# Score products and stack transfers as single steps, and a new order of all engines, in a two-layer cross-attention kernel

## What was changed

The step of thread A that made all products of a score tile is cut in single products (`score`), followed by the step in which VectorE reduces them; the step of thread E becomes two (`score_t`) and the exponential. The step that issued all stack transfers of a split is cut in one per part and side, and the loads of later weights become steps of their own. For the first split alone, VectorE makes the second and third part instead of GpSimd. The cast of the identity and the mask `keep` move from VectorE's preamble to the step `weights`. Each K step holds one product of ones, not two, and there are 36 of them, not 23. The order strings of all engines are new.

```diff
+def stack_steps(kind, b):
+    return ([("stack", kind, b, j, side) for j in range(3) for side in "qk"
+             if not (side == "q" and kind == "pc" or side == "k" and (kind == "qs" or (kind, b) == ("ps", 0)))]
+            + ([("rest", 0)] if (kind, b) == ("ps", 0) else [("rest", 1)] if (kind, b) == ("ps", 2) else []))
...
+def products(t):
+    return QT if UNITS[t // UNIT][0] == "self" else 1
...
-EXPS = [("exp", n) for n in range(TILES)]
+STREAM = [x for ring in RING for x in ([("score", ring[1], i) for i in range(products(ring[1]))] if ring[0] == "max" else [])
+          + [ring] + ([("neg", ring[1] // UNIT)] if ring[0] == "max" and ring[1] % UNIT == UNIT - 1 else [])]
+EXPS = [x for n in range(TILES) for x in (("score_t", n, 0), ("score_t", n, 1), ("exp", n))]
...
-WARM = 23
+WARM = 36
...
     "SP": (
-        "CDCGDGDDCGDGDGCCGCCCLLYZ"
+        "CCDCCGGDGDDGDDDDCDDDDDDGGGCCCGDDDDDDDCCGCDCCCCCCCCCCCCLYLZG"
     ),
...
     "PE": (
-        "KKKKKKKKKKKKCKKCKKGGCKGKGCKDKKKKGGDGDAAGAADAADAADAEAEAGAEEADEAAEWAEEWAAWEAEWEEGAWEEWGAEEDAAGWAGWADCA"
...
+        "KKKKKKKKKKCKKKCKGKKKKGKCKGKKKKKDKKKKGKKKKKKGDGCAAAAGDAAAAKGAADAAAADAAADAAEEEEAAGAAEEEEADEAEAAEAEWEAA"
...
@@ SP
-            def stack(kind, b):
+            def stack(kind, b, j, side):
...
-                for j in range(3):
-                    if j == 0:
-                        sp.wait_ge(first_made[c], n + 1)
-                    else:
-                        sp.wait_ge(part_made[c], 2 * n + j)
...
+                if j == 0:
+                    sp.wait_ge(first_made[c], n + 1)
+                else:
+                    sp.wait_ge(part_made[c], 2 * n + j)
+                for m in range(PRODUCTS):
+                    if side == "q" and Q_PART[m] == j:
+                        sp.dma_start(q_stack[u][m:P:STEP, slot, :, :], src[:, j, 0:TQ]).then_inc(stacked[kind], 16)
+                    if side == "k" and K_PART[m] == j:
...
@@ GpSimd
             def split(kind, b):
+                if (kind, b) == ("ps", 0):
+                    return
...
@@ VectorE, preamble
-            dve.wait_ge(const_loaded, 16)
-            nc.vector.tensor_copy(ident16[:, :], ident).then_inc(ident_set, 1)
...
             def ctx_weights(_):
+                dve.wait_ge(const_loaded, 16)
+                nc.vector.tensor_copy(ident16[:, :], ident).then_inc(ident_set, 1)
...
@@ VectorE, split
+                if (kind, b) == ("ps", 0):
+                    dve.wait_ge(less_made[c], 1)
+                    nc.vector.tensor_copy(part[kind][:, 1, :], rest[c][:, :]).then_inc(part_made[c], 1)
+                    dve.wait_ge(part_made[c], 1)
+                    nc.vector.tensor_tensor(part[kind][:, 2, :], rest[c][:, :], part[kind][:, 1, :], ALU.subtract)\
+                        .then_inc(part_made[c], 1)
...
@@ TensorE
-                for _ in range(2):
-                    mm(ps[:, 4, 0:TQ], ones16[:, 0:P], ones16[:, :], start=True, stop=True)
+                mm(ps[:, 4, 0:TQ], ones16[:, 0:P], ones16[:, :], start=True, stop=True)
...
-            def exp_scores(n):
+            def score_t(n, kt):
...
-                for kt in range(2):
-                    key = P * (2 * p + kt)
...
+                key = P * (2 * p + kt)
+                last = mm(ps[:, 2 + n % 2, kt * TQ:(kt + 1) * TQ], k_stack[u][half(h), b % 2, h // 2, key:key + P],
+                          q_stack[u][half(h), b % 2, h // 2, :], start=True, stop=True)
+                if kt == 1:
+                    last.then_inc(scores_t, 1)
...
-            def max_scores(n):
+            def score(t, i):
...
+                qt, width = (i, TQ) if u == "self" else (p, TC)
+                last = mm(ps[:, at % 2, i * width:(i + 1) * width],
+                          q_stack[u][half(h), b % 2, h // 2, qt * P:(qt + 1) * P],
+                          k_stack[u][half(h), b % 2, h // 2, :], start=True, stop=True)
+                if i == products(t) - 1:
+                    last.then_inc(ring_made, 1)
```

More of the change, by code:

```diff
@@ L134, in phase_steps @@
         return (norm_steps("in", b) + [("load", "x", b + 1), ("affine", "in", b), ("proj", kind, b), ("split", kind, b),
-                ("stack", kind, b)] + [("first_keys", j) for j in range(3) if b == 0] + [("v", "self", b)])
+                *stack_steps(kind, b)] + [("first_keys", j) for j in range(3) if b == 0] + [("v", "self", b)])
     if kind == "pc":
-        return (([("weights", 0)] if b == 0 else []) + [("proj", kind, b), ("split", kind, b), ("stack", kind, b), ("v", "cross", b)])
+        return (([("weights", 0)] if b == 0 else []) + [("proj", kind, b), ("split", kind, b), *stack_steps(kind, b), ("v", "cross", b)])
     if kind == "cn":
@@ L143, in phase_steps @@
         return (attended_steps("self", b) + norm_steps("mid", b)
-                + [("affine", "mid", b), ("proj", kind, b), ("split", kind, b), ("stack", kind, b)])
+                + [("affine", "mid", b), ("proj", kind, b), ("split", kind, b), *stack_steps(kind, b)])
     return (attended_steps("cross", b) + norm_steps("out", b)
             + [("affine", "out", b), ("up", 0, b), ("up", 1, b), ("down", b)])
-STREAM = [x for ring in RING for x in [ring] + ([("neg", ring[1] // UNIT)] if ring[0] == "max" and ring[1] % UNIT == UNIT - 1 else [])]
-EXPS = [("exp", n) for n in range(TILES)]
+def products(t):
[3 more added lines that the diff above has]
+EXPS = [x for n in range(TILES) for x in (("score_t", n, 0), ("score_t", n, 1), ("exp", n))]
 WEIGHTED = [x for n, (u, b, g, p) in enumerate(UNITS)
@@ L200 @@
     "SP": (
-        "CDCGDGDDCGDGDGCCGCCCLLYZ"
+        "CCDCCGGDGDDGDDDDCDDDDDDGGGCCCGDDDDDDDCCGCDCCCCCCCCCCCCLYLZG"
     ),
     "POOL": (
-        "CGADAAADAAACAGDAAAAACAAAAAAAAAAAAACAACAAAAAAACAAACAAAAAAAAAA"
+        "GCADAAADAAGACAADAAACAAAAAAAAAAAAAACAACAAAAAAACAAACAAAAAAAAAA"
     ),
     "ACT": (
-        "CCGGCGCGCCDGDGDDDGCDEEEGEEEWEEWEEEEGDWEEGEEGWDGDCDCEEGEECWEEDECGEEEGWEEEEWGEEWGCCGCEEGEEEGDECEEEEGEW"
-        "EEEGEEEGEWEEGEEEGEEEWEEGEEEEGEEWEEEEEECEEWECGEWECEEWECEEWCEEEECELECEECEEWELCEEELCEELWEELEEEEELEWEEEE"
@@ L209 @@
-        "CEELEEWEELCEWEEECEWEECEEECWEECWEECEELCEEEECLWCEELLEECLELEECELEEEWELEEEELEWEEEEEEEELWELEECEELEEEECWEE"
-        "CEEEECEEEWECLLEEEEWEELEEEEEELWLCYYCCYCCYYLYZLZYYZLLLZZZLZZLYYLLYYZYYZYZZZZYZYZZ"
+        "CCGGCGCGDCCGDGDGDDCDEEEEGEEWEEDGWEEEEGWEEEEDWGDGCDCEEGEECDEECWEGEGEEWEEEEEWEGWCGCGCEEGEEGEEEECEEGEEW"
+        "GEEEEEEGEWEGEEEEEGEWEEDGEEEEGEEWEEEEWECEEECWEECEEWEECGEEWCEEEECELECEECEEWELCEEELECEWELELEEELECEEWEEE"
+        "EEELEEWEELEWCEEECEEWCEEEECEWECEEWCEEEELCEECLCWEELEECELLELECELEEEWEEELEELWEEEEEEEEELWEELEEEECLEEECWEE"
@@ L211 @@
+        "CEEEECEEWEECLEELEEWEELEEEEEELWLCYYCCYCYCYLYZLZYYZLZLZZLLZZLYYLLYYZYYZYZZZZYZYZZ"
     ),
     "DVE": (
[L213 to L216, removed]
@@ L217 @@
-        "LZZZZLZLYYZYYLYZZZZYZ"
+        "CCGCGGGDDAAADAAAAAAADADAAAAAWAADAWACAAWGAAAWAAAGDAADAGAACCAACAAWAACDAAWAAAAWAAAAWAAAAAGAAAACCAAGAAAC"
+        "AAAAAWAAAAAAAAAAWAAGAAAAAAAAWAAGAAAAAAWAAAAAACAWAAAAAWAACCAWAAAAAWAACAAAAAACALAACAACWAACLAALAALAAAAA"
+        "CAWAAAAAWLAAAAAAALAAWAALAALCAAWAALAACCWALAAAAWAAALCAAAACWALAAALAALCLLAAALAAWACACAAACAALAAAAWAAAALAAA"
+        "AALWAAALLAALAALAAAAAAWLAACALAALAAWAACACAAAAAAAAWCALWLWLLCYLYCCLYYLLCLYLZLLYZLYZZYYYZYZYZLZZYYZYYZLYZ"
+        "LZZZZZLLYYZYZYYZZLYZZ"
@@ L225 @@
-        "WLLAECAECLALEEAAWCAEAELAALEAEWAEAELAWEAAEWAALAEAEALEAAWAEEAWAELEEAAWALAAEELLEAAEWALWAEAELCEAAEWACAEA"
-        "ECAEAEWEEAWCEAAEWAEAELLACEAEAWAEAECAWEEACEEAWWEELEELWEELEEWWLWLCYYCYLCYCLCYLCYLCYLZYZZYYZLYLYZLZYZLZ"
-        "YZYZLZLZYLZLZYZYLYYZLYZZYZZYZYZYZLZYYZZZ"
+        "KKKKKKKKKKCKKKCKGKKKKGKCKGKKKKKDKKKKGKKKKKKGDGCAAAAGDAAAAKGAADAAAADAAADAAEEEEAAGAAEEEEADEAEAAEAEWEAA"
+        "EAEAEWGAWEAAEEEWEEEEGAWEEAEAEAWAEEEEADAAWAAAGDWGAAAACDACEAAEAEEAGAEAECEAEACDAWEAAEEEAACEAEAGAEAEWAGA"
@@ new lines @@
+        "AEEEEWEEAAEEDWEAEEEAWEAEAEEGWAAWAAWAGCAACAGACCEAEEAEGAEEAEEGEAEAEEWAEEAEECAGEAEAEEWAEEEEAGAWEEEEAAWA"
+        "EEEAEAGEAEAEEWEAEEAEGAWEAEEAAEWAEAAEEEAGAAEAEEAAEWAAEEAEEAWAGEAAEAEAEWAEAEEAEAGAEAEAEEWAAAAEEEEGWEEE"
+        "AEAAWEAEAEAECAEACAWACEEEAWAEEAEEWCAEAEEEAWEAEAEEWCAWEAEAEECAEEWEAEACEAEAEEWAEEEAECLACEAECEAELCEAEEEA"
+        "WAEAELWEAEAEECLAEEACWEAEAEEWLEAEEAELAWEAEAEAELAEEEAAAECAWEAAAEEAEWEAEAEAEWLEEEAEAWAEAEEAEALEAEAAEAEW"
+        "ALEAEAAEAEWLEAEAAEAEWACAEAELCAEEAWCEEAEEACWEAEEAELWEAEEAECAWEAEEAECWLAAWACEAEAEECAEEEAELWAEEEECAEEEA"
@@ L228 @@
+        "EWALACAWCEAEEACECLEAELAEEAWLEAEAEEWEAELAEECALEAEEAELWAEEEAELAEEAEEWAEAELAEEAWAAWAEEEAEWALEAEAEELEAEW"
+        "AEEALEEAEAELLEAEAEEWAEAEWLAEEEAELAEEEEACWCAEAEECEAEEWEEEAECWALEAEEEALEAEWAEEACEAEEAEWEEAEAECAWEAEEEC"
+        "EEEEAWWEEEELEEEELWEEEELEEEEWWLWLCYYCYLCYCLCLYCLYCYLZYZZYYZLLYYZLZYZYZLZZYLZLZYLZLZYZYLYYZYLZZYZZYZYZ"
+        "YZZLYZYZZ"
     ),
@@ L504, in _ @@
             weights(W_FIRST, W_SECOND, w_second_loaded)
-            def stack(kind, b):
+            def stack(kind, b, j, side):
                 n, c = SPLIT_NO[kind, b], CHAIN_OF[kind, b]
```

(57 more changed lines are left out.)

## The computation

```python
# layer 0, D=128, 16 heads of 8 features; x: (4, 256, 128), ctx: (4, 512, 128)
q = ln(x); q = q + mha16(q, q, q, sa_w*)
q = ln(q); k = ln(ctx, g_k, b_k); v = ln(ctx, g_v, b_v)
q = q + mha16(q, k, v, ca_w*)
x = q + (relu(ln(q) @ w1.T + b1) @ w2.T + b2)
# layer 1, 2 heads of 64 features, hidden 512
x = x + mha2(x, x, sa_w*);    x = x + (silu(x @ wg) * (x @ wu)) @ wd
x = x + mha2(x, ctx, ca_w*);  x = x + (silu(x @ wg) * (x @ wu)) @ wd
# mha: softmax(q k^T / sqrt(dh)) v @ wo
```

## The kernel as it stood

| | |
|---|---|
| three runs, median | 328.19 us (326.9 to 328.55) |
| profiled execution, own time / span | 326.79 / 325.0 us |
| TensorE busy | 310.2 us (95%) |
| VectorE busy | 244.4 us (75%) |
| ScalarE busy | 225.2 us (69%) |
| GpSimd busy | 68.2 us (21%) |
| granted TensorE clock | 9 in all 40 slices |

### Profiler output for the unedited kernel

One profiled execution on the slowest core, in us unless ns is written; L12 is line 12 of the kernel. 1 busy time (PEld: TensorE's weight loads), 2 busy tenths in 40 slices (PEclk: granted clock), 3 DMA queues, 4 the chain that ended last, 5 costly groups with the idle time before them and its releaser, 6 DMA issues.

```text
span 325.0 us, 6735 instructions
## 1 busy us (share of the span) xinstructions
PE 310.2 (95%) x2450; PEld 180.8 (56%) x2450; DVE 244.4 (75%) x499; ACT 225.2 (69%) x489; POOL 68.2 (21%) x227
## 2 busy tenths in 40 slices
PE   8789999989899999999999999999999998999996
PEld 5545455444544555545555455455555756756684
DVE  8469679769888888898897997999842648466534
ACT  3337767648678766887965796858878558569680
POOL 9224322622322222323221413222110000000000
PEclk9999999999999999999999999999999999999999
DMA  5285137441200000031000301000000000000000
GB/s 146 66 218 119 44 83 268 123 122 41 75 8 11 3 2 0 10 89 50 1 4 2 105 2 48 2 16 3 3 0 2 0 2 0 0 2 1 2 16 33
DMA packets 17025, 14.02 MB, mean 43 GB/s; under 512 B 1888, under 2 KB 16096, under 8 KB 16864
## 3 DMA queue, kind: packets, MB, share of 16 engines
q1 hardware_dynamic: 15984, 13.06, 14.6%
q10 hardware_dynamic: 1008, 0.52, 0.6%
HBM read 4.92 MB, written 0.52 MB: 17 GB/s over the span
## 4 chain that ended last, share of the span: by engine, by line
PE 78%; DVE 13%; ACT 3%; issue 2%; DMA 2%; ACTq 1%; POOL 0%; DVEq 0%
PE ps L1094 13%; PE ps L1052 8%; PE ps L1077 6%; PE ps L1264 5%; DVE neg_max L845 4%; PE ps L1272 4%; PE ps L1281 4%; PE ps L1250 4%; PE ps L1073 3%; PE ps L1214 3%; PE ps L979 3%; PE ps L1151 3%; PE ps L1111 3%; PE ps L1234 3%; PE ps L1121 2%
## 5 line engine op out<-in xcount | busy, mean ns | idle before, releaser
L845 DVE TENSOR_REDUCE neg_max<-ps 128x1 f32<-128x512 f32 (+1 forms) x192 | 125.6, 685 | 18.9 <-PE ps L1077 9.5
L675 ACT ACTIVATE probs_t<-ps 128x512 f32<-128x512 f32 x192 | 106.8, 598 | 32.0 <-PE ps L1052 30.4
L1077 PE MATMUL ps<-k_stack_cross,q_stack_cross 64*128 64x512 bf16 x128 | 40.8, 383 | 1.0 <-DVE neg_max L845 0.6
L583 POOL TENSOR_TENSOR neg_part<-neg_max,zeros 128x4 bf16<-128x4 f32 (+1 forms) x48 | 10.6, 221 | 144.8 <-DVE neg_max L845 144.8
L1052 PE MATMUL ps<-q_stack_cross,k_stack_cross 64*128 64x256 bf16 x256 | 38.7, 273 | 0.2 <-DVE q_stack_cross L828 0.2
L1094 PE MATMUL ps<-probs_t,v_ones_cross 128*32 128x256 f32 x512 | 34.0, 385 | 0.4 <-DVE heads L857 0.2
L893 DVE TENSOR_REDUCE b_neg<-ps 128x1 f32<-128x512 f32 (+1 forms) x24 | 15.4, 684 | 8.7 <-PE ps L1214 8.7
L1073 PE MATMUL ps<-k_stack_self,q_stack_self 64*128 64x256 bf16 x128 | 21.6, 273 | 0.3 <-DVE neg_max L845 0.2
L1052 PEld LDWEIGHTS ps<-q_stack_cross,k_stack_cross 64*128 64x128 bf16 x256 | 13.8, 94 | 14.3 <-issue 4.5
L1094 PEld LDWEIGHTS ps<-probs_t,v_ones_cross 128*32 128x32 f32 x512 | 13.9, 109 | 13.1 <-issue 6.1
L1077 PEld LDWEIGHTS ps<-k_stack_cross,q_stack_cross 64*128 64x128 bf16 x128 | 11.3, 93 | 17.2 <-DVE neg_max L845 9.4
(11 more groups left out here) (201 smaller groups left out, 593.7 us busy)
## 6 DMA issues: line engine op xcount, KB each, us to landing
k_stack_cross<-part_pc SPq DMA_DIRECT2D x24, 128.0 KB, 2.4
weights<-w_all SPq DMA_DIRECT2D x1, 1920.0 KB, 8.4
q_stack_self<-part_ps SPq DMA_DIRECT2D x24, 64.0 KB, 2.0
q_stack_cross<-part_qs SPq DMA_DIRECT2D x24, 64.0 KB, 2.0
k_stack_self<-part_ps SPq DMA_DIRECT2D x18, 64.0 KB, 2.0
c_in<-ctx_t SPq DMA_DIRECT2D x4, 256.0 KB, 3.6
weights<-w_all SPq DMA_DIRECT2D x1, 704.0 KB, 5.2
out_t<-b_out_cross SPq DMA_DIRECT2D x4, 128.0 KB, 1.8
```

What stands on the lines that cost most here:

```text
L675: nc.scalar.activation(probs_t[:, n // UNIT % 3, n % UNIT, :, :], ps[:, 2 + n % 2, :].rearrange("p (t q) -> p t q", t=2), ACT.Exp, scale=D ...
L845: nc.vector.tensor_reduce(out, src, AX, ALU.max, negate=True).then_inc(ring_done, 1)
L1077: last = mm(ps[:, i % 2, :], q_stack[u][half(h), b % 2, h // 2, p * P:(p + 1) * P], k_stack[u][half(h), b % 2, h // 2, :], start=True, sto ...
```

## Forecast, written ahead of the run

The prediction took TensorE (95% busy) to set the time from the first scores on, VectorE close behind. It summed 328.2 - 4 (score products) - 0.7 (cast) - 2.5 (earlier scores) = 321.0 us, between 314.5 and 327.

## Measured

The edit saved 1.0% of the run time.

The kernel takes 324.15 us (median of 22 executions, 322.4 to 327.74) against 327.71 us before (22 executions, 326.9 to 328.55): the ratio is 0.9895, with a 95% interval of 0.988 to 0.991, so 3.5 us faster. The profiled execution took 323.71 us, its span is 321.9 us. The times of after have a wider spread for a reason that this study comes back to: in 13 executions the granted TensorE clock was full on average (322.4 to 324.3 us), in the other 9 it was 0.988 to 0.995 (324.9 to 327.7 us).

A forecast was written before the change was run, and what follows sets the result against it.

The forecast's parts named there:

- Score products emitted singly, 4 us: Ordinary score lines, about 55 us of the chain: alternating heads fills both array halves; at most 15 us can go, 4 taken.
- its own remark that cross scores already pair with the exponent's: Score lines: cross score steps already pair with the exponent's products, a reason to take 4 us of at most 15.
- The start, 0.7 us for the cast and 2.5 us for earlier scores: Kernel start: moving the identity cast later gives 0.7 us; first scores, at 20.48 us before, beginning earlier give 2.5 us more.
- The constants load: Kernel start: the identity cast and its constants load stop VectorE; L764 holds the chain from 5.29 for 3.17 us.
- The transfers "no longer stop the queue": Kernel start: stack transfers that no longer stop the queue help the first scores begin earlier, within the 2.5 us term.
- "Layer 1 changes hardly at all": From 240 us on: layer 1 changes hardly at all; the sum has no term for it.
- The way to a slower kernel, a lower clock after fewer products of ones: First stages: TensorE idles, its clock falls to 1.2 GHz, the new order waits on both score streams: about 333 us; slower 0.08.

## Review

### Why the prediction was right, and where it was wrong

The prediction named 321.0 us, 314.5 to 327, and faster; 324.15 us lies inside. The direction held, but half of the expected saving of 7.2 us did not come, and the sum's largest term was wrong. That the time is no further off is in part luck: gains that the sum did not have (1.4 us from 20 to 63 us, 0.7 to 1.1 us at the end) made up for some of the missing 4 us.

- **Score products emitted singly, 4 us: wrong.** The argument was that products of the same head leave half of the array idle, and that single products of other heads would fill it. With the two products of every tile put together again the kernel took 324.31 us, and 126 score tiles took 142.52 instead of 142.26 us: the interleaving is worth 0.3 us. The prediction had generalized from the places where pairs stand alone (0.32 us for two products against 0.34 us for four), while its own remark that cross scores already pair with the exponent's seems to have held for most of the kernel. TensorE's work was as dense both ways: from 90 to 230 us it was busy for 137.57 us with the pairs together and 137.80 us without, so VectorE did not take a saving back either. That products already found a partner on the other half is the likely reason; how many did was not counted. The Trainium skill, in "TensorEngine Tiling (Array Packing)", Key Properties, has it that different tiles can run at the same time. The trace agrees: four products of two heads took 0.34 us.
- **The start, 0.7 us for the cast and 2.5 us for earlier scores: right in kind, too large.** The first score reduction came 1.1 us earlier, though the first scores were issued 2.5 us earlier, because VectorE was busy with other chains; the new start alone gave 1.2 us (ratio 0.9964). Some of it was paid back behind: the steps that the scores had overtaken lengthened the next stretch by 0.9 us when the old order followed. With the identity cast and the first parts made as before, the kernel took 324.93 us, and its two executions at full clock (322.66 and 323.75 us) were no slower: neither can be the bulk. The constants load, which the prediction named beside the cast, held nothing: it was issued at 1.18 us and landed 2.9 us later, ahead of the cast's start at 5.21 us. And with the cast at 1.51 instead of 3.25 us and the old start otherwise, but for the transfer queue, the first normalization came 0.7 us earlier and the first reduction only 0.2 us.
- **The transfers "no longer stop the queue": right, without effect at the place named.** With the third x load back ahead of the first split's transfers TensorE waited 1.00 us for the stacks and issued the first scores at 18.69 instead of 18.00 us, but the first reduction was not later (19.60 against 19.82 us). VectorE was busy with other chains until then.
- **From 20 to 63 us nothing was foreseen, and 1.4 us came.** The stretch from the first to the 37th reduction took 43.62 instead of 45.02 us. The new order behind the start brings it: with the old order there and the new start it took 45.95 us, with the new order and the old start 43.30 us, and with the new order and paired products 43.50 us. Which step does it was not separated.
- **"Layer 1 changes hardly at all": wrong by 0.7 to 1.1 us.** The end took 73.29 instead of 74.37 us, and with the old order of TensorE, VectorE and ScalarE put back there 74.03 us.
- **Between 63 and 89 us 1.3 us were handed back, and the prediction had no term for it.** The new queue order issues 1,920 KB of weights 0.4 us behind the third context's 256 KB. The context lands 4.5 us after its issue (3.2 before), TensorE waits 1.51 us (0.40 before), and three of seven profiles with the load at this place in the queue show the clock at half for 3.4 us soon after. With that one load issued some 20 us later, the wait was 0.34 us, no execution had a mean clock below 0.999 and the kernel took 322.20 us: about 2 us of what the change could have brought were lost here. The Trainium skill, in "DMA: Bandwidth & Descriptors", Issuing engines are not separate DMA queues, says that all transfers run on the same 16 DMA engines and interleave. The trace agrees: the mean busy share of the 16 engines was 0.99 from 66 to 69 us, and they moved 352 GB/s from 69.5 to 72.5 us.
- **The way to a slower kernel, a lower clock after fewer products of ones: half right.** The prediction gave 333 us for it. The full clock came at 9.5 instead of 3.8 us, and in three profiles with the same start where it came at 4.8 to 7.8 us the first reduction was 0.7 to 1.2 us earlier. But 24 ones first, as before, took 325.24 us, no better, and its first reduction came at 19.55 against 19.82 us: the earlier centring paid for most of it. The fall that cost more came at 69 us, behind a wait for a transfer.

**The main cause of the measured 3.5 us** is the new order of the steps, not the single products (324.31 us with the products in pairs again): about 1.2 us from the start (start alone: 326.01 us against 327.34 us), 1.4 us from the first stages behind it, 0.8 us from the middle, of which single products are 0.3 us, and 0.7 to 1.1 us from layer 1's end, less 1.3 us at the third context. The sum of the stretches of the profiled executions is 3.1 us. Start, pairing, layer 1's end and the one load were each tested by a run; the rest of the middle was not. That the order of one step can be worth as much as everything else is shown directly: with only the load of layer 1's weights moved 17 us earlier the kernel took 327.32 us, all the gain gone; moved some 20 us later it took 322.20 us.

### What to carry to other kernels

Count how much of a pairing is already there before giving it a price: take one long stretch in which it would act and ask for its length, not for the cost of the worst pair. When the order of a queue changes, look first at what a large load is issued next to, since it delays small transfers on both sides: here one issued 0.4 us ahead of it by 1.1 us, and those right behind it by some 5 us (7.8 to 8.6 instead of 2.3 to 3.7 us); put it where nothing that is waited for soon follows or shares it. A static order can be judged by marks that all variants share: where the order and the clock were the same, the stretches behind the third context repeated here to 0.02 us, while whole times scattered by 5 us. The stretches near the start did not repeat so well (43.13 to 43.62 us for one order).

### What the runs showed of the hardware that was not expected

**The granted clock falls at waits of about 1.6 us or more, and not in each execution.** One and the same kernel kept a mean clock of 1.000 in 13 of 22 executions; its one profile, among these 13, had a wait of 1.51 us. In the profile with a wait of 1.71 us the half clock began 1.4 us behind the wait and lasted 3.4 us, as in two others; a profile with a wait of 1.83 us shows no fall. With a wait of 3.4 us, from 58.1 to 61.5 us, the half clock began inside the wait, at 59.4 us, and lasted 6.8 us. With a wait of 0.34 us five of five executions had a mean clock of 0.999 or more. What else decides is open. The rise at the start varies as well: it came at 4.8 to 9.5 us behind the same first ten products of ones, and at 3.8 to 4.9 us behind 24 of them. The Trainium skill, in "TensorE: Matmul & The Clock Gate", Part 1, describes activity as what releases the throttle and the moment as varying from run to run. The trace agrees in kind; for the ten products, with small gaps behind them, the spread of 4.8 us is wider than the ±500 ns that the Trainium skill gives there for products back to back.

**A short cast on VectorE ends when a memset of GpSimd ends.** The identity cast took 0.22 us at 15.26 us in the kernel after. In the preamble, beside memsets of GpSimd, it took 3.25 us in the kernel before, and 1.51 us with the old start put back. Rows of VectorE and GpSimd, before:

```profile
5.21 3.25 DVE L764 CAST ident<-constants 128x128 bf16<-128x128 f32 x1
```

```profile
3.13 3.52 POOL L557 MEMSET k_stack_cross<- 128x4096 f32 x1
6.58 1.80 POOL L559 MEMSET q_stack_cross<- 128x2048 f32 x1
```

and with the old start put back:

```profile
5.21 1.51 DVE L781 CAST ident<-constants 128x128 bf16<-128x128 f32 x1
```

```profile
3.13 3.52 POOL L574 MEMSET k_stack_cross<- 128x4096 f32 x1
6.58 1.88 POOL L576 MEMSET q_stack_cross<- 128x2048 f32 x1
```

The cast ends at 8.46 us in the one and at 6.72 us in the other, each time within 0.1 us of the end of a memset (8.38 and 6.65 us): by these rows it got in between the two memsets once, and once it didn't. The load of its constants cannot be the reason, since it had landed by 4.1 us in both. So nearly all of the time that the prediction saw in the cast was a wait. The Trainium skill, in "SBUF — State Buffer", SBUF: two separate sides, says that VectorE, in a two-port mode, and GpSimd share a port pair that one instruction holds until it ends. The ends above fit that; no run here shows in which mode the cast ran.
